# A two-layer vision tower on one core: TensorE multiplies a constant tile in its waits, and the first weights come by ScalarE's queue

## The diff under test

A helper `keep_busy_pe(bank, count)` issues `count` products of `quarter` with itself (128 x 128 by 128 columns, bfloat16) into a PSUM bank that nothing reads then. It stands at eleven places of TensorE's program: 32 before the patches (after `filled` has reached 2, the two memsets of `quarter`), 16 and 10 at the end of attention 0, 12 before the last sums of each layer, 24 between the layers, 16 in attention 1's second step, 14, 8, 14 and 18 at its end. In VectorE's program the memsets of `quarter` come first, and SyncE waits for `filled` at 3 before it stores the zeros. The first half of the patch weights is loaded by ScalarE's queue, ahead of all else there; SyncE's queue keeps the other loads in their order.

```diff
--- before.py
+++ after.py
@@ -297,6 +297,12 @@
         T_BANK = 0
+        def keep_busy_pe(bank, count):
+            for n in range(count):
+                nc.tensor.matmul(ps[:, bank, D:D + P], quarter[:], quarter[:], start=True, stop=True)
         def transpose_pe(pe, n, t, to=ps[:, T_BANK, 0:D]):
             if n in ROUTE_NORM:
@@ -490,9 +496,11 @@
             yield "first", NT - 2, 0
             yield "back", NT - 2, 0
             yield "place", NT - 1, 0
+            yield "busy", 16, 0
             yield "slot", NT - 1, 0
             yield "first", NT - 1, 0
             yield "back", NT - 1, 0
+            yield "busy", 10, 0
         fills = [s for s in order0() if s[0] in ("q", "k", "v", "oT")]
         FILL = {s: n for n, s in enumerate(fills)}
@@ -589,6 +597,8 @@
                     logits_pe(pe, 0, t)
                 elif step == "place":
                     places_pe(pe, 0, t)
+                elif step == "busy":
+                    keep_busy_pe(4, t)
                 elif step == "first":
                     if t == 0:
                         pe.wait_ge(fill_taken, len(fills))
@@ -761,6 +771,7 @@
         def last_back_pe(pe, m):
+            keep_busy_pe(LAST_BANK[0], 12)
             pe.wait_ge(m.z_taken, E + 1)
             for t in range(NT):
                 nc.tensor.matmul(ps[:, LAST_BANK[t], 0:D], back[:, t * P:(t + 1) * P], ye[:, 1, 0, :], start=True, stop=False)
@@ -1249,6 +1260,8 @@
                     yield "sums", n - 3
                 if n % 4 == 2 and n >= 6:
                     yield "divide", (n - 6) // 4
+                if n == 1:
+                    yield "busy", 16
                 if n:
                     yield "kernel", n - 1
                 for step, behind in (("onT", 7), ("out", 8), ("norm", 8), ("rT", 9), ("logit", 10), ("place", 11),
@@ -1262,8 +1275,10 @@
             yield "sums", end - 2
             yield "kernel", end
             yield "sums", end - 1
+            yield "busy", 14
             yield "sums", end
             yield "rT", last - 1
+            yield "busy", 8
             yield "divide", last
             yield "onT", last
             yield "rest", last - 1
@@ -1279,17 +1294,20 @@
             yield "logit", last
             yield "first", 1
             yield "back", 1
+            yield "busy", 14
             yield "place", last
             yield "first", 2
             yield "back", 2
             yield "xin", last
             yield "first", last
             yield "back", last
+            yield "busy", 18
             yield "slot", last - 1
             yield "slot", last
             yield "counts", 0
         def attn1_pe(pe):
+            idle_bank = 7
             pe.wait_ge(rfs_ready, 1)
             pe.wait_ge(filled, 4)
             pe.wait_ge(v_ready, NT)
@@ -1354,6 +1372,9 @@
                     logits_pe(pe, 1, n)
                 elif step == "place":
                     places_pe(pe, 1, n)
+                elif step == "busy":
+                    keep_busy_pe(idle_bank, n)
+                    idle_bank = 4
                 elif step == "first":
                     first_rows_pe(pe, 1, n)
                 elif step == "back":
@@ -1437,14 +1458,13 @@
                     counts_dve(dve, st, 1)
+        halves = [slice(b * KP // 2, (b + 1) * KP // 2) for b in range(2)]
         block = ctx.enter_context(nc.Block())
         @block.sync
         def _(sp):
             sp.dma_start(x_sb[:, 0, :, :].rearrange("p c n -> p (c n)"), x_d[:, 0, :]).then_inc(x_ld[0], 16)
-            for half in range(2):
-                c = slice(half * KP // 2, (half + 1) * KP // 2)
-                sp.dma_start(tokw[:, c, :], tokw_d[:, c, :]).then_inc((tokw_ld, tokw2_ld)[half], 16)
+            sp.dma_start(tokw[:, halves[1], :], tokw_d[:, halves[1], :]).then_inc(tokw2_ld, 16)
             sp.dma_start(x_sb[:, 1, :, :].rearrange("p c n -> p (c n)"), x_d[:, 1, :]).then_inc(x_ld[1], 16)
             sp.dma_start(const[:, 0:C_SLOT], const_d[:, 0:C_SLOT]).then_inc(const_ld, 16)
             for t in range(2, NT):
@@ -1456,7 +1476,7 @@
             sp.dma_start(rfb[:], rf_d).then_inc(small_ld, 16)
             sp.dma_start(alpha[:], alpha_d.broadcast_to([P, E])).then_inc(small_ld, 16)
             sp.dma_start(const[:, C_SLOT:], const_d[:, C_SLOT:]).then_inc(small_ld, 16)
-            sp.wait_ge(filled, 1)
+            sp.wait_ge(filled, 3)
             for n in range(8):
                 sp.dma_start(slots_d.rearrange("(p a r) d -> a p (r d)", p=P, a=2)[n // 4][
                     :, n % 4 * zero.shape[1]:(n % 4 + 1) * zero.shape[1]], zero).then_inc(zeroed, 16)
@@ -1524,6 +1544,8 @@
         @block.tensor
         def _(pe):
+            pe.wait_ge(filled, 2)
+            keep_busy_pe(0, 32)
             pe.wait_ge(tokw_ld, 16)
             for t in range(NT):
                 pe.wait_ge(x_ld[t], 16)
@@ -1536,12 +1558,14 @@
             pe.wait_ge(const_ld, 16)
             attn0_pe(pe)
             moe_pe(pe, 0)
+            keep_busy_pe(7, 24)
             project1_pe(pe)
             attn1_pe(pe)
             moe_pe(pe, 1)
         @block.scalar
         def _(act):
+            act.dma_start(tokw[:, halves[0], :], tokw_d[:, halves[0], :]).then_inc(tokw_ld, 16)
             for t in range(NT):
                 act.wait_ge(emb_mm, t + 1)
                 nc.scalar.mul(h[:, t, :], ps[:, 1 + t, 0:D], EMBED_SCALE).then_inc(emb_h, 1)
@@ -1554,11 +1578,11 @@
         @block.vector
         def _(dve):
             st = Steps(dve, dve_step)
-            nc.vector.memset(zero, 0.0).then_inc(filled, 1)
-            nc.vector.memset(v0[0][:, :, DH0], 1.0).then_inc(ones_ready, 1)
             nc.vector.memset(quarter[:, 0:FEAT], 0.0).then_inc(filled, 1)
             nc.vector.memset(quarter[:, FEAT:P], 0.25 / (P // 2)).then_inc(filled, 1)
+            nc.vector.memset(zero, 0.0).then_inc(filled, 1)
             nc.vector.memset(ones_row[:], 1.0).then_inc(filled, 1)
+            nc.vector.memset(v0[0][:, :, DH0], 1.0).then_inc(ones_ready, 1)
             for t in range(NT):
                 dve.wait_ge(emb_h, t + 1)
                 norm_tile(dve, st, t, h, xn, ln_done[0])
```

## What the kernel has to compute

```python
h = SCALE * patches(x) @ weight.T                      # 768 -> 256
h = h + attn0(layernorm(h))    # 16 heads of 64, softclamp 50 * tanh(s / 50), causal softmax
h = h + moe0(layernorm(h))     # 8 experts, top 2, silu(x w1) * (x w3) -> w2, 1024 wide
h = h + attn1(layernorm(h))    # 16 heads of 16, 64 random features: cos, sin of x @ rf.T,
                               # out = (Qf (Kf^T V)) / (Qf sum Kf)
h = h + moe1(layernorm(h))     # 8 experts, top 2: layernorm, gelu(x fc1 + b1) fc2 + b2
```

## Where the time went without the edit

| what | value |
|---|---|
| median of 3 runs | 410.11 us (408.48 to 411.88) |
| the profiled execution | 412.24 us, span 410.6 us |
| PE busy | 369.8 us (90%), 3456 products |
| DVE, ACT, POOL busy | 234.1, 165.0, 199.7 us |
| chain that ended last, by engine | PE 62%, DMA 12%, DVE 11%, ACT 4%, POOL 4%, issue 4% |
| mean granted clock | 0.94 |

### Profiler output for the unedited kernel

One profiled execution on the slowest core, in us unless ns is written; L12 is line 12 of the kernel. 1 busy time (PEld: TensorE's weight loads), 2 busy tenths in 40 slices (PEclk: granted clock), 3 DMA queues, 4 the chain that ended last, 5 costly groups with the idle time before them and its releaser, 6 DMA issues.

```text
span 410.6 us, 9235 instructions
## 1 busy us (share of the span) xinstructions
PE 369.8 (90%) x3456; PEld 320.7 (78%) x3456; DVE 234.1 (57%) x797; ACT 165.0 (40%) x402; POOL 199.7 (49%) x132
## 2 busy tenths in 40 slices
PE   4999999999869999999997979999967799788886
PEld 3888888888769999999975867888946698777772
DVE  1852254543264554455568246679878556677675
ACT  1145354443124444433341468776600434333330
POOL 0013912004077788998960760033436336777743
PEclk9999999999889999999998998999965689999995
DMA  8999700000015788788138200000000457677423
GB/s 293 402 417 437 311 2 15 13 2 26 2 38 182 275 303 300 314 338 333 40 104 328 85 0 2 0 2 2 26 2 13 140 177 267 241 273 255 138 77 111
DMA packets 15731, 64.53 MB, mean 157 GB/s; under 512 B 2769, under 2 KB 7889, under 8 KB 10961
## 3 DMA queue, kind: packets, MB, share of 16 engines
q1 hardware_dynamic: 14160, 59.88, 38.9%
q0 software_dynamic: 1536, 4.20, 3.2%
HBM read 54.70 MB, written 9.37 MB: 156 GB/s over the span
## 4 chain that ended last, share of the span: by engine, by line
PE 62%; DMA 12%; DVE 11%; ACT 4%; POOL 4%; issue 4%; SPq 2%; DVEq 0%; POOLq 0%
DMA wslot<-blob_dram 10%; PE ps L520 8%; PE ps L861 7%; PE ps L863 6%; PE ps L862 6%; PE ps L527 4%; PE ps L578 4%; PE ps L555 3%; PE ps L1533 3%; PE ps L1321 3%; PE ps L1333 3%; PE ps L1309 3%; PE ps L1167 2%; PE ps L539 2%; POOL area_q L1063 2%
## 5 line engine op out<-in xcount | busy, mean ns | idle before, releaser
L861 PE MATMUL ps<-xeT,wslot 128*128 128x160 bf16 x384 | 83.4, 238 | 8.7 <-DVE xeT L931 6.7
L862 PE MATMUL ps<-xeT,wslot 128*128 128x160 bf16 x384 | 83.0, 237 | 0.0
L1063 POOL TENSOR_TENSOR area_q<-wslot 128x4096 bf16<-128x4096 f32 x8 | 56.1, 7014 | 24.8 <-DMA wslot<-blob_dram 24.8
L1069 POOL TENSOR_TENSOR area_w<-wslot 128x2048 bf16<-128x2048 f32 x16 | 57.6, 3601 | 17.6 <-DMA wslot<-blob_dram 17.5
L861 PE MATMUL ps<-hid,wslot 128*128 128x160 bf16 x256 | 54.6, 236 | 0.0
L862 PE MATMUL ps<-hid,wslot 128*128 128x160 bf16 x256 | 54.5, 236 | 0.0
L863 PE MATMUL ps<-hid,area_w 128*128 128x160 bf16 x256 | 54.4, 235 | 0.0
L863 PE MATMUL ps<-xeT,area_q 128*128 128x160 bf16 x256 | 54.0, 234 | 0.0
L861 PEld LDWEIGHTS ps<-xeT,wslot 128*128 128x128 bf16 x384 | 38.3, 100 | 13.9 <-issue 5.9
L949 DVE TENSOR_TENSOR ps<-act_g,ps 128x160 f32<-128x160 f32 x64 | 21.0, 329 | 38.5 <-ACT act_g L907 38.5
L943 DVE TENSOR_TENSOR hid<-ps,hid 128x160 bf16<-128x160 f32 x128 | 39.7, 315 | 1.1
(11 more groups left out here) (207 smaller groups left out, 826.4 us busy)
## 6 DMA issues: line engine op xcount, KB each, us to landing
wslot<-blob_dram SPq DMA_DIRECT2D x8, 2048.0 KB, 8.1
wslot<-blob_dram SPq DMA_DIRECT2D x16, 1024.0 KB, 6.2
wslot<-blob_dram SPq DMA_DIRECT2D x8, 1031.0 KB, 5.1
slots_dram<-hid SPq DMA_DIRECT2D x8, 544.0 KB, 12.5
xe<-slots_dram SPq DMA_DIRECT2D x14, 128.0 KB, 2.5
slots_dram<-ye SPq DMA_DIRECT2D x14, 128.0 KB, 1.8
area_x<-x_dram SPq DMA_DIRECT2D x4, 384.0 KB, 6.1
area_w<-wq_dram SPq DMA_DIRECT2D x1, 1024.0 KB, 8.9
```

The source lines that it names most:

```text
L861: nc.tensor.matmul(out, w_high[:, s, high_at:high_at + P], x_high, start=first, stop=False)
L862: nc.tensor.matmul(out, w_high[:, s, high_at:high_at + P], x_low, start=False, stop=False)
L1063: nc.gpsimd.tensor_tensor(w_low1[L][:, s, :], wslot[:, s, 0:SECOND[L]], w_high[:, s, 0:SECOND[L]], ALU.subtract).then_inc(main[L].low1_rea ...
L1069: nc.gpsimd.tensor_tensor(w_low2[:, s, :], wslot[:, s, o:o + KF * D], w_high[:, s, o:o + KF * D], ALU.subtract).then_inc(main[L].low2_read ...
```

## On the chip

Faster: a run takes 0.95% less time than it did.

The changed kernel took 407.73 us (median of 22 runs, 405.21 to 413.23) where the kernel before took 411.90 us in the same comparison (22 runs, 408.48 to 415.06): ratio 0.9905, 95% interval 0.9877 to 0.9932. Ratios leave out runs that are over 1.5% above the fastest of the same kernel (of the changed kernel those of 411.60 and 413.23 us), medians are over all runs. The profiled execution took 408.67 us, span 407.0 us.

A forecast was written before the change was run, and what follows sets the result against it. TensorE's clock falls to half mostly after waits, costing time where the next step waits for TensorE. Terms summed to 6.45 us, 412.24 to 405.8 us; forecast 405.9 us, 1.0% below the 410.11 us median, range 402.8 to 409.2 us.

The forecast's parts named there:

- Rival A: Whole kernel: only the start pays, later gaps still let the clock fall or move the fall; 408.1 us, chance 0.2.
- Rival B: Whole kernel: the low clock is cheap anyway, 2 to 3 us the likely gain; 407.5 us, chance 0.12.
- rival C: Layer 1's first expert: longer row wait puts its second half at half clock, 1.7 us back; 407.6 us, chance 0.08.
- Start: Before the patches: 32 stand-ins raise the clock at 5.8 us, not 9.69; gain 1.85 us, 2.05 with the queue.
- The queue: First patch weights issued by ScalarE at 0.86 us, later SyncE loads move up; gain 0.2 us, between 0 and 0.44.
- the first product later than 5.3 us: Start of the patches: listed among the signs that would show the prediction wrong.
- End of attention 0: Layer 0: expert 1's rows land at 128.2 us whatever TensorE's clock, so gain only 0.15 us; dip at 105.3 us: 0.
- Between the layers: Before layer 1: 24 stand-ins hold the clock, first tile's q and k take 2.03 us, not 3.50; gain 1.47 us.
- last `sums`: End of attention 1: 14 stand-ins hold the clock, `sums` takes 0.96 us, not 1.89; gain 0.93 us.
- Start of attention 1: Second step: 16 stand-ins, four-head product takes 1.15 us, not 1.65; gain 0.6 us, bounds 0 and 1.7.
- Last sums: Kernel's end: 12 stand-ins, 0.70 us a pair instead of 1.22; gain 1.25 us, bounds -0.45 and 1.4.
- Rival D: Whole kernel slower: a constant tile doesn't raise the clock, stand-ins delay real work 2.4 us; 412.5 us, chance 0.04.

The follow-up runs named there:

- later_only: Changed kernel without the 32 start stand-ins, loads by SyncE's queue, all ten later groups kept: 409.26 us, 0.9938 to the kernel before.
- row_wait: Changed kernel plus 48 stand-ins in layer 1 before the wait for expert 1's rows: 405.18 us, 0.9847 to the kernel before.
- no_queue: Changed kernel with its first weights loaded by SyncE's queue again, all 176 stand-ins kept: 407.91 us, 0.9854 to the kernel before.
- no_tail: Changed kernel without the 40 stand-ins (8, 14, 18) at the end of attention 1: 407.14 us, 0.9871 to the kernel before.
- zero_tile: Changed kernel with all stand-ins multiplying a tile of zeros by itself instead of the constant tile: 407.96 us, 0.9878 to the kernel before.
- start_only: Kernel before plus only the 32 start stand-ins and their memset order, loads by SyncE's queue: 411.53 us, 1.0007.
- queue_only: Kernel before with only the first half of the patch weights moved to ScalarE's queue and the changed memset order, no stand-ins: 411.89 us, 1.0016.
- start_again: Same code as start_only (32 start stand-ins alone on the kernel before), measured on another chip: 411.60 us, 0.9927.
- start_38: Kernel before plus 38 start stand-ins instead of 32, nothing else, loads by SyncE's queue: 411.57 us, 0.9957.
- best: Changed kernel, first weights on SyncE's queue, 64 stand-ins before layer 1's second rows, 12 more in attention 0: 404.72 us, 0.9778 to the kernel before.
- best_38: best with 38 start stand-ins instead of 32 and without the 40 at attention 1's end, on another chip: 408.32 us, 0.9871 to the kernel before.

## Review

### Why the prediction was right, and where its steps were wrong

The sign and the range held (407.7 us in 402.8 to 409.2), and so did the gain, 4.2 us in the medians both times. That the gain fits so well is luck in part. The sum of the terms was 6.45 us; it became 4.2 us by a look at the spread of three runs, not by a term, and the steps held less well than their sum: several errors cancel. In absolute time the prices of A, B and C (408.1, 407.5 and 407.6 us) lie nearer to 407.73 us than the forecast's 405.9. With the later groups are the changed kernel, `later_only`, `row_wait`, `no_queue`, `no_tail` and `zero_tile`; without them the kernel before, `start_only`, `queue_only`, `start_again` and `start_38`. Means over these traces:

| step | forecast, us gained | without | with | measured gain |
|---|---|---|---|---|
| end of the patches, start stand-ins (3 traces without, 10 with) | 1.85 | 18.17 | 16.86 | 1.3 |
| first product, ScalarE's queue (8 traces without, 5 with) | 0.2 | 5.24 | 5.48 | -0.24 |
| attention 0 to its experts' second rows | 0.15 | 104.22 | 101.69 | 2.5 |
| from there to layer 0's last sums | 0 | 85.24 | 85.79 | -0.5 |
| last sums to attention 1's first `kernel` | 1.47 | 31.49 | 29.61 | 1.9 |
| to attention 1's last `sums` | 0.6 | 55.21 | 55.50 | -0.3 |
| last `sums` | 0.93 | 1.89 | 1.18 | 0.7 |
| to layer 1's experts | 0 | 17.32 | 17.32 | 0 |
| layer 1's experts (`row_wait` left out) | 0 | 80.23 | 81.60 | -1.4 |
| last sums to the end | 1.25 | 9.63 | 9.43 | 0.2 |

The gains sum to 4.4 us without the queue's row, which is inside the first one; the timed gain is 3.9 us (0.95% of 411.9). The rows are means of few executions, with falls of the clock at different places in each, so their tenths mean little.

**Start.** The mechanism is there, but not in every execution. In 7 of 10 traces with these stand-ins the products are at full pace by 4.7 to 7.1 us and the patches end 1.8 us earlier (mean 16.37 us); in three they reach it at 8.96, 9.10 and 10.03 us and end at 18.0 us. The forecast took one value for what is a chance. The three timed kernels with the start alone measured 1.0007, 0.9927 and 0.9957: about 0.4% in the mean, 1.5 us (0.3% by the medians of all runs). That the clock rises a fixed 4.4 us after the first product was read from one execution.

**The queue.** Wrong in sign: the early issue is seen (0.86 us against 1.30), yet the first product comes 0.24 us later in the mean; "the first product later than 5.3 us" was on the prediction's own list of what would be wrong. `no_queue` against the changed kernel tells nothing finer than that. The rule of the Trainium skill ("Trainium Kernel Development and Optimization", Key Constraints) allowed at most 0.44 us; the DMA share of 1.00 to 1.06 agrees with it and spoke for nothing at all, which was the better reading. Where it goes shows in the landings. With both queues the first patch tile and the weights' first half are issued at the same 0.86 us; the tile, which landed at 4.1 to 4.5 us, now lands at 5.1 to 5.3, and the weights, issued 0.44 us earlier, land at 5.34 to 5.50 us instead of 5.07 to 5.42. The product needs both, and the DMA engines were full before. Why the pair lands later than the weights alone did was not tried.

**End of attention 0.** The step that failed most: "the rows of expert 1 land at 128.2 us" was taken as a wall that no clock moves. The wall is real, but its place was an accident of one execution, and a dip that was put at nothing moves it too.

Of SyncE's two loads of those rows the second took 1.64 us to issue in the profiled execution, in the others 0.43 us. The timeline of the kernel before, SyncE:

```profile
124.81 0.33 SPq L1058 DMA_DIRECT2D xe<-slots_dram  x1
125.18 1.64 SPq L1059 DMA_DIRECT2D xe<-slots_dram  x1
```

and of the changed kernel, GpSimd's last scatter, SyncE's first load of the rows and TensorE's weight loads around their first use:

```profile
120.49 0.96 POOL L677 DMA_INDIRECT slots_dram<-xn,slot  x1 [0.30 <-issue]
...
122.92 0.33 SPq L1069 DMA_DIRECT2D xe<-slots_dram  x1
...
124.97 0.10 PEld L874 LDWEIGHTS ps<-xeT,area_q 128*128 128x128 bf16 x1
125.12 0.14 PEld L736 LDWEIGHTS ps<-const,xe 128*128 128x128 f32 x1
```

The rows land at 125.08 us and TensorE takes them at 125.12, 0.15 us behind the weight load before, where the pace is 0.07. In all six kernels with the later groups, `best` and `best_38` left out, it is so: TensorE takes the rows 0.04 us after they land, as the kernel before did (128.18 and 128.23). TensorE at full clock meets the wall again, only earlier. Without stand-ins the rows of three traces lie ready for 2.6 to 2.8 us (`start_only`, `queue_only`, `start_38`), and the half clock, 6.8 us of it, is paid in full.

And TensorE's clock does move the rows. Counted from the small loads' first product, SyncE's first load of them is issued after 98.8 to 99.0 us in the eight traces without a dip that begins between 103 and 107 us, and after 100.5 to 101.4 us in the five with it (the kernel before, `queue_only`, `start_again`, the changed kernel, `no_queue`). The prediction put that dip at 0 and said that no clock of TensorE's moves the scatters; the traces put it at 1.6 us and more. The 2.5 us of the table thus hold the accident, the half clock that the stand-ins remove, and the dip, which more of the kernels without stand-ins happened to meet (3 of 5) than of those with them (2 of 6).

**Between the layers, last `sums`.** Right in mechanism and near in size: 1.9 for 1.47, 0.7 for 0.93. The 14 stand-ins do not always hold the clock: with the same 1.35 us left idle the last `sums` took 1.06 to 1.08 us in six traces, 1.74 in `later_only` and 1.81 in `best`.

**Start of attention 1.** Zero instead of 0.6. Three of the five traces without stand-ins had no half clock there. In those three and in `best_38`, all with half clock between the layers, the second `kernel` starts 3.0 us after the first; where the clock held between the layers, 3.6 us after, and the time to the last `sums` is longer by the same 0.6 us (55.5 against 54.9 us). The rows of the changed kernel, ScalarE, VectorE and GpSimd, and then VectorE's of `best_38`:

```profile
242.85 1.23 ACT L1397 ACTIVATE area_x<-area_a 128x512 f32<-128x512 f32 x2 [1.31 <-DVE area_a L1413]
...
239.65 0.81 DVE L1233 TENSOR_SCALAR qks<-qks 128x128 f32<-128x128 f32 x1
...
236.77 3.60 POOL L1080 TENSOR_TENSOR area_w<-wslot 128x2048 bf16<-128x2048 f32 x1
```

```profile
241.58 0.22 DVE L1237 TENSOR_SCALAR qks<-qks 128x128 f32<-128x128 f32 x1
```

ScalarE waits for VectorE, and VectorE is late by one step, the scaling of `qks`: 0.81 us instead of 0.22. In all seven traces with the long step it starts while GpSimd still works on the next weights and ends 0.08 us after GpSimd does (240.45 and 240.37 us here); where GpSimd has ended before, it takes 0.22 us. A faster projection brings this step forward into GpSimd's last piece, and the 0.6 us that the clock would give is lost there.

**Layer 1's experts: rival C, at 0.08, is what happened besides the forecast.** The price it named was 1.7 us; measured are 1.4 us in the mean, though single traces spread by 3 to 4 us in both groups (78.3 to 82.0 without, 80.3 to 83.3 with). Its condition came true as it was written: half clock at or behind the rows' wait in all six traces with the later groups, in three of the five without. How it works is in the chain of waits of the changed kernel:

```profile
322.64 0.48 PE ps L736
...
329.86 0.40 ACT yT L837
330.28 0.33 SPq L1069
330.61 0.04 issue
330.65 0.43 SPq L1070
331.08 0.04 issue
331.13 5.12 DMA wslot<-blob_dram
```

and of `best`:

```profile
327.46 0.40 ACT yT L839
327.88 0.33 SPq L1073
328.25 0.43 SPq L1074
328.72 5.02 DMA wslot<-blob_dram
```

From the rows to SyncE's next loads it is 7.64 us in the changed kernel (330.28 - 322.64) and 4.77 us in `best` (327.88 - 323.11). Over the 13 traces that time has three levels, by the half clock in it: 4.8 us with none (`start_only`, `queue_only`, `best`, `best_38`), 6.3 to 6.5 us with 3.4 us of it (six traces), 7.6 to 7.9 us with 6.8 us (the changed kernel, `no_queue`, `start_again`). Behind it the chain is SyncE and the weights' transfers, one expert in 9.3 to 10.7 us in every kernel, so TensorE's clock seems to count no longer: the half clock costs once, about 1.6 or 2.9 us, and that is what `best` takes back. A longer wait makes it more likely, but does not set its size. Behind waits of 2.9 us and more (3.97 us in the changed kernel) all six traces have half clock, for 3.4 or for 6.8 us; of the five with waits of 1.5 to 2.2 us (1.73 us in the kernel before) two have none, two 3.4 and one 6.8 us; of the two with no wait, none has any.

**Last sums.** The 1.25 us was not the stand-ins' to give. In the profiled execution of before the sums took 10.86 us to the end, in `start_only`, `queue_only`, `start_again` and `start_38`, which have none of the 12, 9.3 us each, as in most kernels that have the 12. The profiled execution had met a fall that those four don't, and the prediction said so of the whole but not of this term.

**Rival A** (only the start pays) is refuted: `later_only` keeps 0.6% without it. **Rival B**: the Trainium skill ("TensorE: Matmul & The Clock Gate", Part 1) puts the penalty of the ramp below 1% of a typical kernel's span. For the ramp at the start the runs agree: 0.4% for the stand-ins there. Read as a bound on all that the clock can give, as the prediction read it, it does not hold: `best`, which does nothing else than hold the clock, gained 2.2%, the greater part of it at falls further on. Its other half, that the number of slow products varies from run to run, is what the starts show. **Rival D**: the stand-ins do hold the clock, with zeros too, and its price is seen only where they meet half clock and late work, as in `best_38`.

### What to carry to other kernels

Stand-ins pay where a stretch at half clock would fall on work that the chain waits for; find these places by what follows the low stretch (here one half of one expert, 3 us), not by how long the stretch is (24 us at attention 1's end cost next to nothing). Choose a group's length with half clock in mind too, at which it took 2.74 us instead of 1.51 (a shorter group was not tried), and look for the wait that the faster work now meets further on: it is the next place for a low clock. Before a wait of the trace is taken for a wall, see whether the rows that make it have their usual durations, and whether a low stretch before it has moved them. Look also at what the other engines do at the time to which the work moves: one step of VectorE's took back what the clock gave.

### What the runs showed of the hardware

- The same code reaches full clock at the start at 7.12 us in one execution and at 10.03 us in another, with the same 3.6 us of stand-ins ahead of the first product. What decides is open.
- Two comparisons of the same two kernels on two chips gave ratios of 1.0007 and 0.9927, with intervals of ±0.3 and ±0.4%; by the medians of all runs 0.9998 and 0.9955.
- A scaling of a 128 x 128 float32 tile on VectorE took 0.22 us in six traces and 0.81 to 0.82 us in the seven in which GpSimd's product was still running; it ended 0.08 us after GpSimd's.
- With the first two transfers issued together on two queues, the first landed 0.6 to 1.2 us later than when they were issued 0.44 us apart on one, and the second no earlier.
- Products of zeros hold the granted clock as products of a constant do (0.979 and 0.971 in the mean).
- TensorE stood still for 1.54 us between two of the last sums with nothing but issue to show for it (`best_38`); half clock began 1.9 us after it.
